# Normalized y on DVE and another order of POOL's work in a graph network kernel

## The chip, the cores and the metric

The kernel runs on one core of one Trainium2 chip. The metric is the device time of one execution in microseconds, as the median of several runs. The engines are TensorE (PE in the views, with its weight loads as PEld), VectorE (DVE), ScalarE (ACT), GpSimd (POOL) and SyncE (SP), which issues the DMAs.

## The reference

128 batches of 64 nodes with 256 features go through a layer norm with ReLU, a block of three graph attention layers (below), a second layer norm with ReLU and a last linear map with a sum of label biases. In each of the three layers:

```python
si = x @ attn_w[l, :d]; sj = x @ attn_w[l, d:]
scores = si[:, :, None] + sj[:, None, :] + attn_b[l]
scores = jnp.where(scores >= 0, scores, 0.2 * scores)
attn = softmax(jnp.where(mask, scores, -inf))
agg = jnp.einsum('bij,bjd->bid', attn, x)
h = layernorm(x + agg, g1[l], beta1[l])
ff = gelu(h @ W1[l] + b1[l]) @ W2[l] + b2[l]     # 256 -> 1024 -> 256
x = layernorm(h + ff, g2[l], beta2[l])
```

All outputs are float32. The kernel makes products of float32 accuracy from three float16 products each (high parts and remainders).

## The kernel before

The rows are 16 groups of 512 (R = 4 tiles of 128 rows). A unit is one group in one layer; there are 48 units, one per slot. The string ORDER (line 62) says which layer each slot works on; a group's next layer comes at least four slots after its last. The outer loop is `body(j)` over the slots, written once for each engine, and each engine runs its own list of instructions in that order. Names of units: `now` is unit j, `w` is j+1, `s` is j+2, `e` is j+3, `v` is j-1, `a2` and `a3` are j-2 and j-3. DVE, ACT and TensorE divide a slot further into C = 8 steps c, one for each chunk of 128 hidden features.

What one unit does, in order:

- As `s`: DVE computes the attention dots of x (line 852, four at c = 0 and four at c = 1), POOL spreads them to a diagonal (`diag`, 555), TensorE sums them into ps_t (1118), DVE makes scores, leaky, row_max and shifted (886 to 895), ACT the exp (725, with a table load), DVE normalizes (923 to 927).
- As `w`: TensorE turns the attention weights (1073), ACT copies them (704), TensorE mixes them with x (1090), which gives u in PSUM. DVE takes u's statistics (870) and at the end of c = 2 aggregates them to mean and variance (832 to 835). POOL computes `rstd` by a pow and `shift` = -mean * rstd (`scale_and_shift`, 538 and 540). ACT writes h, half before and half behind the gelu of c = 3 (673, 708), then h_hi (714); DVE writes h_lo (904) at c = 5. Two transposing DMAs bring both to `ht`. POOL computes hb = h * g1 (588) and then hb = hb + c1 (604), two buffers of it.
- As `now`: TensorE's first product of chunk c (1035) goes to one of three PSUM buffers, ACT applies gelu (681) and splits off act_hi (685), DVE act_lo (977, for chunk c-1 at the end of step c), and TensorE's second product (1048) follows three steps later. The first product of step c waits for act_lo of chunk c-3. The last three second products fall into the next slot.
- As `v`: DVE writes y = ps_f + hb (878) at c = 3 and takes its statistics (825); aggregated at the end of c = 3. POOL computes y's `rstd` and `shift`. ACT writes the normalized y into the same tile (`xn = y`, 730) at c = 5. POOL computes x = xn * g2 + beta2 (622, 626), which the dots of a later slot read. For a group's last layer the addend is `x_again`, the input loaded a second time, to which POOL has added beta2 (571).
- As `a2` and `a3`, after a group's last layer: the second layer norm (744, 748, 919), the label counts (694, 1103) and the last map (1135, 943).

POOL's list in `body(j)` before: enter(e) | diag of s | x_again of v | pow and shift of the last norm | pow and shift of u for w | hb's product for w | pow and shift of y for v | hb's sum for w | x for v.

The wait ahead of h on ACT, which the change leaves as it is, is that all products of earlier units are done:

```python
act.wait_ge(u_rstd, w.done(2, 2))
wait(act, hg_ready, w.done(R))      # R products for each unit before w
wait(act, h_lo_ready, w.done(1))
```

Of the kernel before, what the change touches and what calls it, by code (L numbers as in the profile page):

```python
# [32 lines left out]
ALU = mybir.AluOpType  # L33
# [87 lines left out]
def gnn_block(nc, x, adj, adjt_g, attn_w, attn_b, w1, b1, w2, b2, g1, g1_row, beta1, beta1_row, g2, beta2, wl, lab, out):  # L121
# [7 lines left out]
    with ctx:  # L129
# [249 lines left out]
        def upto(v, each):  # L379

            return v.done(each, each)
# [128 lines left out]
        def _(pool):  # L510
# [47 lines left out]
            def body(j):  # L558
# [5 lines left out]
                if j == -2:  # L564
                    enter(e)
                if v.ends():

                    g = v.group()
                    pool.wait_ge(x_again_loaded, g * 16 + 16)
                    for r in range(R):  # L570
                        nc.gpsimd.tensor_tensor(x_again[:, r, :], x_again[:, r, :], beta2_r[:, L - 1, :], ALU.add).then_inc(x_again_ready, 1)
                if a2.ends() and now.there():
# [7 lines left out]
                if j == -1:  # L580
                    spread_sums(s)
                    enter(e)
                    pool.wait_ge(rows_in, 16 * 5)
                if w.there():
                    pool.wait_ge(h_ready, w.done(R, R))
                    wait(pool, y_ready, upto(v, 2))
                    for r in range(R):
                        nc.gpsimd.tensor_tensor(hb[w.j % 2][:, r, :], h[:, r, :], g1_r[:, w.p, :], ALU.mult).then_inc(hg_ready, 1)  # L588
                if v.there():
                    pool.wait_ge(y_var, v.done(2, 2))  # L590
                    scale_and_shift(LN_Y, y_rstd, v.done(2, 1))
                if a2.ends() and not now.there():
# [3 lines left out]
                if j == -1:  # L596
# [3 lines left out]
                    pool.wait_ge(c1_ready, 1)  # L600
                if w.there():
                    pool.wait_ge(hg_ready, w.done(R, R))
                    for r in range(R):
                        nc.gpsimd.tensor_tensor(hb[w.j % 2][:, r, :], hb[w.j % 2][:, r, :], c1_r[:, w.p, :], ALU.add).then_inc(hb_ready, 1)  # L604
                if j < TURN and j == 1:

                    pool.wait_ge(rows_scaled, 2)
                if v.there():


                    if v.p < L - 1:
                        to, rest = xs[X_OF[v.following().j]], lambda r: beta2_r[:, v.p, :]

                        wait(pool, mixed, X_FREED[v.following().j] * 2)
                    else:
                        to, rest = x2[v.group() % 2], lambda r: x_again[:, r, :]
                        wait(pool, result_ready, (v.group() - 1) * 2)
                    for r in range(R):
                        if r in shared(v):
                            continue  # L620
                        pool.wait_ge(xn_ready, v.done(R, r + 1))
                        nc.gpsimd.tensor_tensor(to[:, r, :], xn[:, r, :], g2_r[:, v.p, :], ALU.mult).then_inc(xg_ready, 1)  # L622
                        pool.wait_ge(xg_ready, v.done(R, r + 1))
                        if v.p == L - 1 and r == 0:
                            pool.wait_ge(x_again_ready, (v.group() + 1) * R)
                        nc.gpsimd.tensor_tensor(to[:, r, :], to[:, r, :], rest(r), ALU.add).then_inc(x_ready, 1)  # L626

            program(body)

        @block.scalar  # L630
        def _(act):
# [32 lines left out]
            def body(j):  # L664
                a3, a2, v, now, w, s, e = (Unit(j + i) for i in (-3, -2, -1, 0, 1, 2, 3))
                for c in range(C):
# [51 lines left out]
                    if c == 4 and s.there():  # L718
# [4 lines left out]
                        for i in range(2):  # L723
                            rows = slice(i * N, (i + 1) * N)
                            nc.scalar.activation(expd[rows, :, rows], shifted[rows, :, :], ACT.Exp, bias=ln_sp[rows, :]).then_inc(exp_ready, 1)  # L725
                    if c == 5 and v.there():

                        act.wait_ge(y_rstd, v.done(2, 2))
                        for r in range(R):
                            nc.scalar.activation(xn[:, r, :], y[:, r, :], ACT.Identity, bias=shift[:, LN_Y, r:r + 1],  # L730
                                                 scale=rstd[:, LN_Y, r:r + 1]).then_inc(xn_ready, 1)
                    if c in (1, 2) and j not in (-2, -1):
# [33 lines left out]
        def _(dve):  # L766
# [59 lines left out]

            def aggregate(ln, mv_done, mv_value, var_done, eps=EPS, scale=1.0):

                for r in range(R):
                    nc.vector.bn_aggr(mv[:, ln, r, :], stats[:, ln, r, :]).then_inc(mv_done, 1)
                dve.wait_ge(mv_done, mv_value)
                nc.vector.tensor_scalar(var[:, ln, :], mv[:, ln, :, 1], eps, scale, ALU.add, ALU.mult).then_inc(var_done, 1)
                nc.vector.tensor_scalar(neg_mean[:, ln, :], mv[:, ln, :, 0], -1.0, None, ALU.mult).then_inc(var_done, 1)  # L835

            def body(j):
                a3, a2, v, now, w, s, e = (Unit(j + i) for i in (-3, -2, -1, 0, 1, 2, 3))
                for c in range(C):
# [60 lines left out]
                    if c == 5 and w.there():  # L900
# [3 lines left out]
                        nc.vector.scalar_tensor_tensor(out=h_lo[:, :, :], in0=h[:, :, :], scalar=SA, in1=h_hi[:, :, :],  # L904
                                                       op0=ALU.mult, op1=ALU.subtract).then_inc(h_lo_ready, 1)
                    if c == 5 and a2.ends() and a2.group() == G - 1:
                        dve.wait_ge(adjt_loaded, G * 32)
# [72 lines left out]
                    if tail_step:  # L980
                        aggregate(LN_Y, y_mv, v.done(R, R), y_var)
                    if mix_step:
# [204 lines left out]
```

## Time and profile before

| what | value |
|---|---|
| median of 3 runs | 1348.7 us (1348.41 to 1348.93) |
| the profiled execution's own time | 1348.55 us |
| its span | 1346.4 us |
| granted TensorE clock, mean | 0.99 |
| TensorE busy | 1271.3 us, 94% |
| DVE busy | 1109.9 us, 82% |
| ACT busy | 1061.1 us, 79% |
| POOL busy | 880.3 us, 65% |

The span is the time between the first and the last instruction that the profile shows; the execution's own time has 2.15 us more around it. A busy share is an average over the whole span. An engine's idle time costs nothing as long as no other engine waits for what it does next.

### The profile page before, as it was taken

The page shows a single profiled execution, that of the slowest core. Times are in us where ns is not written, and L with a number is a line of the kernel's source. Part 1 is how long each engine was busy: PE and PEld are TensorE (multiplying, and loading weights), DVE is VectorE, ACT ScalarE, POOL GpSimd, SP SyncE. Part 2 cuts the span into 40 slices and gives each one's busy share as a digit, 9 for nine tenths or more (in the row PEclk, how much of TensorE's full clock was granted, in tenths as well). Part 3 has the DMA queues.
Part 4 walks back from the last instruction along what each step waited for, and adds up shares of the span by engine and source line. Part 5 has one row for each costly group of instructions (what it writes and reads, how often), then busy time and mean ns, then how long its engine had stood idle before and what let it go on. Part 6 is the DMA issues. An engine that isn't in the chain of part 4 may idle for free.

```text
span 1346.4 us, 25112 instructions
## 1 busy us (share of the span) xinstructions
PE 1271.3 (94%) x8496; PEld 884.4 (66%) x8496; DVE 1109.9 (82%) x3242; ACT 1061.1 (79%) x1735; POOL 880.3 (65%) x1153
## 2 busy tenths in 40 slices
PE   5799999989999999999999999999999999999995
PEld 4576666666666667676676767767676776776663
DVE  6888888888888889888888988888988778878655
ACT  3777877878788878878887888788978877777883
POOL 2655765775666856776676667658775775676662
PEclk9899999999999999999999999999999999999997
DMA  8211211213223222231322213123220311211133
GB/s 278 40 48 32 37 48 32 62 33 56 60 48 80 59 56 52 36 75 28 64 59 55 52 27 82 32 55 87 56 52 17 70 34 32 46 26 32 40 86 102
DMA packets 177679, 76.28 MB, mean 57 GB/s; under 512 B 146128, under 2 KB 173840, under 8 KB 177552
## 3 DMA queue, kind: packets, MB, share of 16 engines
q1 hardware_dynamic: 177552, 74.69, 24.3%
q8 instruction: 67, 1.10, 0.3%
q14 instruction: 60, 0.49, 0.1%
HBM read 32.72 MB, written 8.39 MB: 31 GB/s over the span
## 4 chain that ended last, share of the span: by engine, by line
PE 40%; ACT 21%; DVE 16%; POOL 9%; issue 9%; DMA 3%; SPq 0%; ACTq 0%; POOLq 0%; DVEq 0%
PE ps_h L1035 15%; PE ps_f L1048 15%; ACT ps_h L681 5%; DVE dots_junk L852 5%; PE ps_a L1090 4%; DVE act_lo L977 4%; ACT y L730 3%; ACT L681 2%; ACT L725 2%; DMA stage<-in_x 2%; ACT act_hi L685 2%; DVE stats L870 2%; PE ps_a L1135 2%; POOL rstd L538 2%; PE ps_t L1073 1%
## 5 line engine op out<-in xcount | busy, mean ns | idle before, releaser
L1035 PE MATMUL ps_h<-ht,w_hi 128*128 128x512 f16 x1536 | 458.1, 380 | 21.3 <-DVE act_lo L977 15.2
L1048 PE MATMUL ps_f<-w_hi,act_hi 128*128 128x256 f16 x1536 | 419.2, 273 | 14.7 <-DVE y L878 14.0
L1048 PE MATMUL ps_f<-w_hi,act_lo 128*128 128x256 f16 x1536 | 419.2, 273 | 0.0
L1048 PE MATMUL ps_f<-w_lo,act_hi 128*128 128x256 f16 x1536 | 419.2, 273 | 0.0
L681 ACT ACTIVATE ps_h<-ps_h,b_f 128x512 f32<-128x512 f32 x384 | 251.2, 654 | 168.1 <-PE ps_h L1035 166.6
L977 DVE SCALAR_TENSOR_TENSOR act_lo<-ps_h,act_hi 128x512 f16<-128x512 f32 x384 | 263.5, 686 | 131.6 <-ACT act_hi L685 127.8
L588 POOL TENSOR_TENSOR hb<-h,g_r 128x256 f32<-128x256 f32 x192 | 192.2, 1031 | 180.2 <-ACT h L708 180.2
L1035 PE MATMUL ps_h<-ht,w_lo 128*128 128x512 f16 x768 | 291.6, 380 | 0.0
L685 ACT ACTIVATE act_hi<-ps_h 128x512 f16<-128x512 f32 x384 | 229.3, 597 | 12.2
L1035 PEld LDWEIGHTS ps_h<-ht,w_hi 128*128 128x128 f16 x1536 | 147.3, 98 | 136.2 <-DVE act_lo L977 24.0
L538 POOL TENSOR_TENSOR rstd<-var,half 128x4 f32<-128x4 f32 x128 | 134.2, 1048 | 118.2 <-DVE neg_mean L835 118.2
L1048 PEld LDWEIGHTS ps_f<-w_hi,act_hi 128*128 128x128 f16 x1536 | 150.6, 98 | 70.0 <-issue 23.7
L1048 PEld LDWEIGHTS ps_f<-w_lo,act_hi 128*128 128x128 f16 x1536 | 150.5, 98 | 51.1 <-issue 0.3
L1048 PEld LDWEIGHTS ps_f<-w_hi,act_lo 128*128 128x128 f16 x1536 | 150.5, 98 | 17.6
L604 POOL TENSOR_TENSOR hb<-hb,c_r 128x256 f32<-128x256 f32 x192 | 151.6, 819 | 0.2
L1035 PEld LDWEIGHTS ps_h<-ht,w_lo 128*128 128x128 f16 x768 | 75.2, 98 | 90.9 <-issue 0.6
L852 DVE CUSTOM_DVE_ANT_0 dots_junk<-xs,attn_r,attn_b_r 128x256 f32<-128x256 f32 x192 | 123.0, 641 | 10.0 <-POOL xs L626 7.8
L852 DVE CUSTOM_DVE_ANT_0 dots_junk<-xs,attn_r 128x256 f32<-128x256 f32 x192 | 124.6, 649 | 0.0
L626 POOL TENSOR_TENSOR xs<-xs,beta_r 128x256 f32<-128x256 f32 x128 | 101.0, 789 | 10.0
L730 ACT ACTIVATE y<-y,shift,rstd 128x256 f32<-128x256 f32 x192 | 99.1, 589 | 9.0 <-POOL shift L540 9.0
L622 POOL TENSOR_TENSOR xs<-y,g_r 128x256 f32<-128x256 f32 x128 | 104.9, 819 | 0.0
L1090 PE MATMUL ps_a<-xs,pt 128*128 128x256 f32 x384 | 94.4, 389 | 6.6 <-ACT pt L704 6.3
(105 smaller groups left out, 1917.5 us busy)
## 6 DMA issues: line engine op xcount, KB each, us to landing
x_in<-in_x SPq DMA_DIRECT2D x16, 512.0 KB, 4.6
stage<-in_x SPq DMA_DIRECT2D x16, 512.0 KB, 3.9
out<-stage SPq DMA_DIRECT2D x32, 256.0 KB, 2.2
stage<-in_w SPq DMA_DIRECT2D x6, 1024.0 KB, 7.9
adjt_in<-in_adj_t SPq DMA_DIRECT2D x32, 128.0 KB, 3.3
adj_in<-in_adj SPq DMA_DIRECT2D x16, 128.0 KB, 2.6
attn_r<-in_attn_w SPq DMA_DIRECT2D x1, 768.0 KB, 5.2
ht<-h_hi SPq DMA_TRANSPOSE x48, 3.1
```

The costliest lines, as they stand in the source:

```text
L538: nc.gpsimd.tensor_tensor(rstd[:, ln, :], var[:, ln, :], half[:, :], ALU.pow).then_inc(done, 1)
L588: nc.gpsimd.tensor_tensor(hb[w.j % 2][:, r, :], h[:, r, :], g1_r[:, w.p, :], ALU.mult).then_inc(hg_ready, 1)
L604: nc.gpsimd.tensor_tensor(hb[w.j % 2][:, r, :], hb[w.j % 2][:, r, :], c1_r[:, w.p, :], ALU.add).then_inc(hb_ready, 1)
L622: nc.gpsimd.tensor_tensor(to[:, r, :], xn[:, r, :], g2_r[:, v.p, :], ALU.mult).then_inc(xg_ready, 1)
L681: nc.scalar.activation(held[:, :], held[:, :], ACT.Gelu, bias=b1_f[:, now.p, c:c + 1], scale=1.0 / (SA * SW)).then_inc(act_ready, 1)
L685: nc.scalar.activation(act_hi[:, c % RING, :], held[:, :], ACT.Copy, scale=SA).then_inc(act_hi_ready, 1)
L730: nc.scalar.activation(xn[:, r, :], y[:, r, :], ACT.Identity, bias=shift[:, LN_Y, r:r + 1], scale=rstd[:, LN_Y, r:r + 1]).then_inc(xn_read ...
L852: nc.vector.tensor_tensor_reduce(dots_junk[:, i, :], xs[X_OF[s.j]][:, r, :], attn_r[:, s.p, i, :], 1.0 / SA, attn_b_r[:, s.p:s.p + 1] if i ...
L977: nc.vector.scalar_tensor_tensor(out=act_lo[:, chunk % RING, :], in0=ps_h[(of.j * C + chunk) % HELD][:, :], scalar=SA, in1=act_hi[:, chunk ...
L1035: mm = nc.tensor.matmul(ps_h[(v.j * C + c) % HELD][:, :], a[:, v.p, k, c * P:(c + 1) * P], ht[v.j % 2][:, b, :, k, :], start=(k == 0 and n ...
L1048: mm = nc.tensor.matmul(ps_f[r // 2][:, r % 2, :], a[:, c % RING, r * P:(r + 1) * P], b[:, v.p, c, :], start=(c == 0 and r % 2 == 0 and n ...
L1090: mm = nc.tensor.matmul(ps_a[r // 2][:, r % 2, :], pt[:, r, :], xs[X_OF[w.j]][:, r, :], start=True, stop=True)
```

## The change

- y's normalization moves from ACT to DVE, into step c = 5 behind h_lo: one tensor_scalar for each tile, (y - mean) * rstd, with mean and rstd as one number for each partition. So POOL computes only the pow for y, no shift, and DVE no negated mean.
- POOL's list in `body(j)` after: enter(e) | diag of s | pow and shift of the last norm | pow and shift of u for w | hb's product for now | x_again of v | pow of y for v | x for v | hb's sum for now. So hb of a unit is computed a slot later than before; DVE needs it at c = 3 of the slot after that. Nothing else is changed.

```diff
-                if v.ends():
-                    g = v.group()
-                    pool.wait_ge(x_again_loaded, g * 16 + 16)
-                    for r in range(R):
-                        nc.gpsimd.tensor_tensor(x_again[:, r, :], x_again[:, r, :], beta2_r[:, L - 1, :], ALU.add).then_inc(x_again_ready, 1)
...
-                if w.there():
-                    pool.wait_ge(h_ready, w.done(R, R))
-                    wait(pool, y_ready, upto(v, 2))
+                if now.there():
+                    pool.wait_ge(h_ready, now.done(R, R))
+                    wait(pool, y_ready, a2.done(2, 2))
                     for r in range(R):
-                        nc.gpsimd.tensor_tensor(hb[w.j % 2][:, r, :], h[:, r, :], g1_r[:, w.p, :], ALU.mult).then_inc(hg_ready, 1)
+                        nc.gpsimd.tensor_tensor(hb[now.j % 2][:, r, :], h[:, r, :], g1_r[:, now.p, :], ALU.mult).then_inc(hg_ready, 1)
+                if v.ends():
+                    g = v.group()
+                    pool.wait_ge(x_again_loaded, g * 16 + 16)
+                    for r in range(R):
+                        nc.gpsimd.tensor_tensor(x_again[:, r, :], x_again[:, r, :], beta2_r[:, L - 1, :], ALU.add).then_inc(x_again_ready, 1)
                 if v.there():
-                    pool.wait_ge(y_var, v.done(2, 2))
-                    scale_and_shift(LN_Y, y_rstd, v.done(2, 1))
+                    pool.wait_ge(y_var, v.done(1, 1))
+                    nc.gpsimd.tensor_tensor(rstd[:, LN_Y, :], var[:, LN_Y, :], half[:, :], ALU.pow).then_inc(y_rstd, 1)
...
-                if w.there():
-                    pool.wait_ge(hg_ready, w.done(R, R))
-                    for r in range(R):
-                        nc.gpsimd.tensor_tensor(hb[w.j % 2][:, r, :], hb[w.j % 2][:, r, :], c1_r[:, w.p, :], ALU.add).then_inc(hb_ready, 1)
...
+                if now.there():
+                    pool.wait_ge(hg_ready, now.done(R, R))
+                    for r in range(R):
+                        nc.gpsimd.tensor_tensor(hb[now.j % 2][:, r, :], hb[now.j % 2][:, r, :], c1_r[:, now.p, :], ALU.add).then_inc(hb_ready, 1)
...
-                    if c == 5 and v.there():
-                        act.wait_ge(y_rstd, v.done(2, 2))
-                        for r in range(R):
-                            nc.scalar.activation(xn[:, r, :], y[:, r, :], ACT.Identity, bias=shift[:, LN_Y, r:r + 1],
-                                                 scale=rstd[:, LN_Y, r:r + 1]).then_inc(xn_ready, 1)
...
+                    if c == 5 and v.there():
+                        dve.wait_ge(y_rstd, v.done(1, 1))
+                        for r in range(R):
+                            nc.vector.tensor_scalar(xn[:, r, :], y[:, r, :], mv[:, LN_Y, r, 0:1], rstd[:, LN_Y, r:r + 1],
+                                                    ALU.subtract, ALU.mult).then_inc(xn_ready, 1)
```

## Rows read from the trace of the kernel before

**Rows 1.** The page's first part: busy us (share), instructions.

```profile
PE 1271.3 (94%) x8496; PEld 884.4 (66%) x8496; DVE 1109.9 (82%) x3242; ACT 1061.1 (79%) x1735; POOL 880.3 (65%) x1153
```

**Rows 2.** Windows view: length, busy us of each engine, clock, DMA share, GB/s.

```profile
80.00:290.00 210.00, 198.19 (x1324) 136.17 (x1322) 178.30 (x498) 161.85 (x263) 141.43 (x176) 1.00 0.20 44
...
577.00:816.00 239.00, 234.06 (x1581) 162.83 (x1579) 204.34 (x591) 198.00 (x325) 165.20 (x215) 1.00 0.24 52
```

**Rows 3.** List of waits, whole span: total us, times, longest us.

```profile
POOL hb L588 <- ACT h L708: 180.2, 47, 6.8
...
DVE act_lo L977 <- ACT act_hi L685: 127.8, 98, 4.1
...
ACT h L673 <- POOL shift L540: 37.1, 23, 6.8
...
DVE dots_junk L852 <- POOL xs L626: 7.8, 11, 1.1
```

**Rows 4.** Chain of waits, an early slot: start us, us, engine, result, line.

```profile
206.36 1.03 POOL rstd L538
...
217.98 2.06 ACT y L730 x4
...
223.17 0.87 DVE dots_junk L852
...
227.25 0.39 DVE dots_junk L852
...
232.05 1.03 POOL rstd L538
```

**Rows 5.** Durations: minimum/median/maximum ns; the last is the page's group.

```profile
L588 POOL TENSOR_TENSOR hb<-h,g_r x192: 716/732/1772, 36.0 to 1279.9; 128x256 f32<-128x256 f32 x192
...
L936 DVE TENSOR_SCALAR off<-adj_f x16: 293/699/701, 8.1 to 1018.5; 128x256 f32<-128x256 f32 x16
...
L730 ACT ACTIVATE y<-y,shift,rstd 128x256 f32<-128x256 f32 x192 | 99.1, 589 | 9.0 <-POOL shift L540 9.0
```

**Rows 6.** Timeline of POOL, an early slot: start us, us.

```profile
210.88 3.82 POOL L588 TENSOR_TENSOR hb<-h,g_r 128x256 f32<-128x256 f32 x4 [3.22 <-ACT h L708]
...
215.89 3.23 POOL L604 TENSOR_TENSOR hb<-hb,c_r 128x256 f32<-128x256 f32 x4
...
225.56 0.79 POOL L626 TENSOR_TENSOR xs<-xs,beta_r 128x256 f32<-128x256 f32 x1
```

**Rows 7.** Timeline of ACT, middle: h's first half in four slots, y in one.

```profile
665.44 1.02 ACT L673 ACTIVATE h<-ps_a,shift,rstd 128x256 f32<-128x256 f32 x2 [0.28 <-POOL shift L540]
...
675.73 2.07 ACT L730 ACTIVATE y<-y,shift,rstd 128x256 f32<-128x256 f32 x4
677.70 0.63 ACT L681 ACTIVATE ps_h<-ps_h,b_f 128x512 f32<-128x512 f32 x1
...
692.60 1.00 ACT L673 ACTIVATE h<-ps_a,shift,rstd 128x256 f32<-128x256 f32 x2
...
719.36 1.00 ACT L673 ACTIVATE h<-ps_a,shift,rstd 128x256 f32<-128x256 f32 x2
...
744.97 1.02 ACT L673 ACTIVATE h<-ps_a,shift,rstd 128x256 f32<-128x256 f32 x2 [0.28 <-POOL shift L540]
```

**Rows 8.** Timeline of DVE, the middle slots.

```profile
655.17 0.93 DVE L852 CUSTOM_DVE_ANT_0 dots_junk<-xs,attn_r,attn_b_r 128x256 f32<-128x256 f32 x1 [1.10 <-POOL xs L626]
...
677.07 1.40 DVE L825 BATCH_NORM_STATS2 stats<-x_in 128x6 f32<-128x256 f32 x4
...
689.11 0.16 DVE L835 TENSOR_SCALAR neg_mean<-mv 128x4 f32<-128x4 f32 x1
...
699.23 0.70 DVE L936 TENSOR_SCALAR off<-adj_f 128x256 f32<-128x256 f32 x1
```

**Rows 9.** Timeline of TensorE, the first product of step 7.

```profile
701.78 0.59 PE L1035 MATMUL ps_h<-ht,w_hi 128*128 128x512 f16 x2
```

**Rows 10.** Timeline of POOL, middle: u's pow behind x_again.

```profile
690.50 1.01 POOL L538 TENSOR_TENSOR rstd<-var,half 128x4 f32<-128x4 f32 x1
```

More of the change, by code:

```diff
@@ L825, in statistics, with aggregate @@
                     nc.vector.bn_stats(stats[:, ln, r, :], of[:, r, :]).then_inc(done, 1)
-            def aggregate(ln, mv_done, mv_value, var_done, eps=EPS, scale=1.0):
+            def aggregate(ln, mv_done, mv_value, var_done, eps=EPS, scale=1.0, mean=True):
                 for r in range(R):
@@ L834, in aggregate @@
                 nc.vector.tensor_scalar(var[:, ln, :], mv[:, ln, :, 1], eps, scale, ALU.add, ALU.mult).then_inc(var_done, 1)
-                nc.vector.tensor_scalar(neg_mean[:, ln, :], mv[:, ln, :, 0], -1.0, None, ALU.mult).then_inc(var_done, 1)
+                if mean:
+                    nc.vector.tensor_scalar(neg_mean[:, ln, :], mv[:, ln, :, 0], -1.0, None, ALU.mult).then_inc(var_done, 1)
             def body(j):
@@ L980, in body @@
                     if tail_step:
-                        aggregate(LN_Y, y_mv, v.done(R, R), y_var)
+                        aggregate(LN_Y, y_mv, v.done(R, R), y_var, mean=False)
                     if mix_step:
```

## The prediction

> **What bounds the kernel now.** I read the page's busy shares first: TensorE is busy 94% of the span and no other engine over 82% [rows 1]. Such an average says nothing about a stage, so I cut the span into stretches with the windows view [rows 2]. Early (80 to 290 us, where one slot takes 25.7 us) TensorE is idle 11.8 of 210 us. In the middle (577 to 816 us, three slots in 79.5 us) it is idle 4.9 of 239 us, 0.55 us a slot. So in the middle TensorE sets the pace within 2%, and no relief of another engine can give back more than 0.55 us a slot; early it can give 1.4 (11.8 us in 8.2 slots).
>
> Next the chain of waits in one early slot [rows 4]. It holds hardly any matmul. It is a ring through three engines: DVE's u statistics, POOL's pow (206.36) and shift, ACT's h, h_hi, exp, gelu and y (217.98), DVE's act_lo and, in this slot, the split of a weight, the dots from 223.17 on, DVE's u statistics again, POOL's pow (232.05), h. It closes on itself in 25.69 us (232.05 - 206.36), which is that slot's time. This ring is the second bound, level with TensorE in the middle and above it early. The list of waits [rows 3] agrees: ACT waits 23 times for POOL's shift ahead of h. What sits on the ring, and what only hangs from it, decides this change.
>
> **Part 1: hb's product moves a slot and stands in front of h.** Before, POOL multiplies h by g1 after h is written; it waits 180.2 us in 47 waits for that h [rows 3] and nothing on the ring waits for it. After, in slot j POOL does u's pow and shift for unit j+1 and only then the four products that read the h of unit j. ACT's line 670 is unchanged: before it overwrites h it waits until the products of all units before w are done, and these now include the four just queued. So h starts not at the shift's end but four products later. Four products cost 3.82 us where DVE's h_lo ran beside them [rows 6]; the median one is 0.732 us [rows 5], and four of the same shape, hb's sum, take 3.23 us beside DVE's softmax work [rows 6]. At the new place DVE runs two short operations of the softmax with both operands in SBUF, so I take 3.3 us, between 2.8 (four medians, less their overlap) and 4.0. Behind ACT's wait are queued gelu(3), act_hi(3), the rest of h, h_hi and all that follows in ACT's order, and DVE and TensorE wait for these: it is on the ring in full, +3.3 us.
>
> **Part 2: y leaves ACT.** y's four instructions take 2.06 us on the ring [rows 4]; they start 1.97 us ahead of the next gelu (675.73, 677.70) [rows 7]. Taken away: -1.97 us a slot. The pow for y goes in front of x; its shift (0.2 us) and neg_mean (0.17 us, pitch 0.08) go, neither on the ring.
>
> **Part 3: four xn on DVE.** The only DVE instruction of this kind and size is the mask's tensor_scalar: 0.293 us at least and 0.699 in the median of its 16 executions [rows 5]; the one at 699.23 took 0.70 [rows 8]. xn runs right behind h_lo, while POOL starts on x as soon as the first xn lands: one at 0.3, three at about 0.6 us pitch, 2.1 us (0.9 if none collides, 2.8 if all do). DVE has waits for ACT's act_hi of 127.8 us in all [rows 3], 2.7 us a slot and in steps 5 to 7, so in a plain slot this hides. It does not in two of three middle slots. Where the next input's statistics (1.40 us, at 677.07) and two result instructions stand in steps 6 and 7 [rows 8], act_lo(6) ends 1.7 us later than ACT alone would make it; where the mask's two stand in step 5 (699.23) it ends 0.4 us later, and act_lo(4), which TensorE's first product of step 7 needs (701.78 in the trace, with no gap before it) [rows 9], comes at about 705.4, a stall of over 3 us that TensorE has to find elsewhere.
>
> The row shows 0.29 us against 0.70 us for the same mask instruction, so POOL and DVE do hold each other up [rows 5]. The Trainium skill, page "SBUF — State Buffer", section "Who interferes with whom", explains it: a tensor_scalar that uses both of DVE's ports, or a DVE instruction with two SBUF inputs, takes a port pair shared with GpSimd as an exclusive lock, so whichever starts second waits for the whole of the other. By that rule the trace agrees, and all of xn beside x would cost four times 0.70, 2.8 us, where the sum has 2.1. The page "Perfetto Trace Analysis", section "Optimizing Scalar/DVE Operations", speaks against the move in general: when DVE is saturated, it says, work may better go to Scalar. Here DVE is the busier one, 82% against 79%.
>
> **Part 4: POOL's order.** x no longer stands behind hb's sum, so by my placing it starts some 2 us earlier, and hb's sum goes last. Before, x ends at 226.3 and overlaps four dots, which then take 0.87 instead of 0.39 us (227.25) each [rows 4, 6]; 11 times the dots even wait for x, 7.8 us in all, once per three middle slots (655.17) [rows 3, 8]. After, x ends before the dots, but hb's sum (3.2 us) runs there instead and collides in the same way. Early that spares 0.5 us (one dot of four at 0.39); in three middle slots 1.4 (hb's sum is over when the late dots begin), 0.4 and, with the vanished wait of 1.1, 1.2 us. Behind hb's sum is queued POOL's diag, for which TensorE's spread waits: it is needed when the dots end, 2 us or more after hb's sum, so hidden. x_again goes behind u's pow: in one of three middle slots u's pow stood behind it and its DMA and ran at 690.50 although neg_mean started at 689.11 [rows 8, 10]; 1.2 us come off the ring there. Its 1.01 us and the shift's 0.3 end at 691.8, but h starts at 692.60 [rows 7], since ACT is still at the entry normalization; some 0.6 us of that, and an estimated 0.5 us at the last normalization in another slot, now hide under the new wait.
>
> **Sum.** Early slot: +3.3 - 1.97 - 0.5 is +0.8. Three middle slots, by the starts of h at 665.44, 692.60, 719.36 and 744.97 [rows 7]: +3 x 3.3, -3 x 1.97, -1.2 - 0.6 - 0.5 for x_again and ACT's hidden work, -1.4 - 0.4 - 1.2 for the dots, +1.7 + 0.4 for DVE's late act_lo: 9.9 - 5.9 - 2.3 - 3.0 + 2.1 = +0.8, or 0.27 a slot. Nine early slots at 0.8 give 7 us, 37 later ones at 0.27 give 10; the tail, where y's chain is in the open, saves about 1 (a shift and a shorter first xn). +16 us on the profiled execution's 1348.55 us (span 1346.4 and 2.15 around it), which stands 0.15 us under the median of 1348.7: about 1365 us.
>
> This is a small difference of large terms. Every 0.1 us in the product's four counts 4.6 us in the end. Product at 2.8 us: -23 us, 1342. Product at 4.0: +32. xn at 2.8: +0.7 us in the third to half of the slots where DVE is late, +11 to +16. The bad ends together reach 1410; the good ends, with the dots free as well, TensorE's content, 1324.
>
> **Rivals.**
> Relief wins (faster). The mechanism is the same ring with the sign turned: if four products and what DVE does to them cost under about 2.9 us, and the dots run free of hb's sum, the ring falls below TensorE's content and the kernel gains what TensorE idles: 0.5 us in 37 slots and 0.5 to 1 in nine early ones, 1348.6 - 18 - 7, about 1324; half of it, 1337, is likelier. For it: the median product is 0.732 us, the ring loses 1.97 us for certain. Against it: POOL's idle time before u's pow can't take the products, since they stand behind the pow; all of them fall between the shift and h. Chance 0.20.
> Port fights. xn, leaky, shifted, dots all collide with POOL, products take 3.8 us or more: +0.8 to +1.3 us a slot, 1385 to 1410. For it: the mask's tensor_scalar is at 0.70 us in the median already; against it: DVE's idle 2.7 us a slot. Chance 0.13.
> Cancel. All terms as above with the product at 3.0: within 0.2%, 1346 to 1351. Chance 0.07.
> Forecast: h late by the product, mostly paid back, 1351.5 to 1385. Chance 0.60.
>
> Within 0.2% is 2.7 us, about what a measurement of this kernel can tell from no change. Slower by more: 0.60 + 0.13 = 0.73; within: 0.07; faster: 0.20. The range 1342 to 1390 leaves out the better part of the faster case and most of the port fights.
>
> **What the changed profile should show.** POOL's hb product stands right behind u's shift with no wait for ACT's h, four in about 3.3 us; ACT's h waits in nearly all of 47 slots, and its releaser is the product, some 3 us after the shift. ACT's busy time falls by the 99.1 us of y's group [rows 5], DVE's rises by 50 to 125 (192 xn at 0.3 to 0.7 us, less 8 for neg_mean). The first xn is near 0.3 us, the others 0.6 to 0.7. TensorE waits for act_lo in steps 5 to 7 more than before. The dots no longer wait for POOL's x. If h does not wait for the product, or the four take 2.8 us, the forecast is wrong to the fast side; if xn's mean is 0.7 us and act_lo(4) holds up TensorE in every slot, to the slow side.

## The result: slower, and twice as much as forecast

| | before | after |
|---|---|---|
| median | 1348.7 us | 1381.1 us (1380.2 to 1385.2, 4 runs) |
| ratio to before | 1 | 1.0247, 95% interval 1.0226 to 1.0267 |
| profiled execution, its span | 1348.55, 1346.4 us | 1380.58, 1378.8 us |

The change costs 32.4 us where the forecast was 16 (1365). The sign came as predicted, and so did the new wait of h. The time lies in the range, but the size is off by a factor of two.

The page's first part, and the windows view of the same two stretches as in [rows 2], both after:

```profile
PE 1283.8 (93%) x8496; PEld 889.6 (65%) x8496; DVE 1204.2 (87%) x3386; ACT 975.4 (71%) x1543; POOL 836.5 (61%) x1105
```

```profile
80.00:290.00 210.00, 192.85 (x1253) 129.84 (x1251) 187.77 (x486) 141.49 (x219) 129.86 (x163) 0.98 0.19 44
577.00:816.00 239.00, 228.08 (x1530) 157.77 (x1528) 215.22 (x593) 177.31 (x281) 150.01 (x197) 0.99 0.25 52
```

Against [rows 1, 2]: ACT has lost 86 us (99 forecast) and DVE has gained 94 (50 to 125); TensorE is now idle 17 of 210 us early and 11 of 239 in the middle, where it was 12 and 5. No engine has become the bound; the ring turns more slowly.

List of waits after, whole span (total us, times, longest us):

```profile
POOL rstd L591 <- DVE var L829: 89.1, 45, 3.8
POOL xs L618 <- DVE y L906: 73.1, 32, 3.8
...
PE ps_h L1037 <- DVE act_lo L979: 59.4, 38, 3.9
ACT h L674 <- issue: 53.9, 31, 4.5
DVE act_lo L979 <- ACT act_hi L686: 32.8, 37, 3.7
ACT h L674 <- POOL hb L582: 21.6, 13, 3.0
```

The new wait of h is there: 44 times, 75 us (for 31 of them the profile names no releaser), where ACT waited 23 times for the shift [rows 3]. POOL no longer waits for h (180.2 us in [rows 3]) and the dots no longer wait for x. DVE's idle time ahead of act_lo, 127.8 us in [rows 3], is down to 32.8: xn now stands in that time. TensorE waits 59.4 us for act_lo, where it waited 15.2 before:

```profile
PE ps_h L1035 <- DVE act_lo L977: 15.2, 24, 1.6
```

Timeline of POOL after, one early slot (start us, us):

```profile
214.75 1.02 POOL L538 TENSOR_TENSOR rstd<-var,half 128x4 f32<-128x4 f32 x1 [2.61 <-DVE neg_mean L831]
215.84 0.20 POOL L540 TENSOR_TENSOR shift<-neg_mean,rstd 128x4 f32<-128x4 f32 x1
216.00 3.27 POOL L582 TENSOR_TENSOR hb<-h,g_r 128x256 f32<-128x256 f32 x4
...
225.40 0.76 POOL L618 TENSOR_TENSOR xs<-y,g_r 128x256 f32<-128x256 f32 x1 [3.78 <-DVE y L906]
...
231.75 4.31 POOL L627 TENSOR_TENSOR hb<-hb,c_r 128x256 f32<-128x256 f32 x4
```

The same slot on ACT, DVE and TensorE:

```profile
219.35 1.02 ACT L674 ACTIVATE h<-ps_a,shift,rstd 128x256 f32<-128x256 f32 x2 [3.99 <-issue]
```

```profile
224.85 2.26 DVE L906 TENSOR_SCALAR y<-y,mv,rstd 128x256 f32<-128x256 f32 x4
...
232.79 0.95 DVE L848 CUSTOM_DVE_ANT_0 dots_junk<-xs,attn_r,attn_b_r 128x256 f32<-128x256 f32 x1
233.67 0.94 DVE L848 CUSTOM_DVE_ANT_0 dots_junk<-xs,attn_r 128x256 f32<-128x256 f32 x1
```

```profile
227.76 0.60 PE L1037 MATMUL ps_h<-ht,w_hi 128*128 128x512 f16 x2 [2.28 <-DVE act_lo L979]
```

The shift ends at 216.04, the four products at 219.27, and h starts at 219.35. The products take the 3.3 us of the forecast. But the last line of POOL is not as forecast: hb's sum runs from 231.75 to 236.06 over all four dots, each of which takes 0.87 us to the next as in [rows 4], and it is itself stretched to 4.31 us.

Middle slots after: ACT's first half of h, then DVE.

```profile
658.11 1.02 ACT L674 ACTIVATE h<-ps_a,shift,rstd 128x256 f32<-128x256 f32 x2 [1.43 <-POOL hb L582]
...
684.05 1.02 ACT L674 ACTIVATE h<-ps_a,shift,rstd 128x256 f32<-128x256 f32 x2 [1.13 <-issue]
...
711.34 1.02 ACT L674 ACTIVATE h<-ps_a,shift,rstd 128x256 f32<-128x256 f32 x2 [0.75 <-issue]
```

```profile
655.51 1.02 DVE L886 SCALAR_TENSOR_TENSOR leaky<-score 128x256 f32<-128x256 f32 x1
656.56 0.42 DVE L889 TENSOR_REDUCE row_max<-leaky 128x4 f32<-128x256 f32 x1
...
663.61 2.26 DVE L906 TENSOR_SCALAR y<-y,mv,rstd 128x256 f32<-128x256 f32 x4
```

**Slot times.** Where the time went is best read from the starts of h_hi, one per unit, in each trace. All rows below are differences of such starts, in us; "triple" is the sum of three neighbouring slots of the repeating middle pattern, "tail" the span after the last start.

| kernel | to first | 9 early slots | 24 middle | 14 late | tail | a plain early slot | triple |
|---|---|---|---|---|---|---|---|
| before | 33.7 | 228.8 | 644.7 | 369.6 | 69.6 | 25.69 | 79.5 |
| after | 34.5 | 242.6 | 656.3 | 376.6 | 68.8 | 27.01 | 81.4 |
| after less before | +0.8 | +13.8 | +11.6 | +7.0 | -0.8 | +1.32 | +1.9 |
| forecast | 0 | +7 | the two together +10 | | -1 | +0.8 | +0.8 |

**The clock.** The forecast had no term for TensorE's granted clock. After the change it falls to its lower level (1.2 instead of 2.4 GHz, 0.5 of full speed) six times between 60 and 1300 us, where it did so once before. (Over the whole span the means are alike, 0.989 and 0.990, since the kernel before has longer such stretches at its start and in its tail.) One of the six, windows view and TensorE's timeline:

```profile
744.00:748.00 4.00, 1.72 (x14) 1.17 (x12) 3.85 (x6) 3.90 (x7) 2.08 (x3) 1.00 0.71 131
748.00:752.00 4.00, 3.79 (x10) 1.37 (x11) 3.39 (x6) 3.89 (x7) 3.77 (x6) 0.57 0.92 183
```

```profile
748.21 1.03 PE L1037 MATMUL ps_h<-ht,w_hi 128*128 128x512 f16 x2 [2.49 <-DVE act_lo L979]
```

TensorE has waited 2.49 us for act_lo, and the two matmuls behind the wait take 1.03 us instead of 0.60. The triple in which this falls takes 1.9 us more than its neighbours, and the slot of another such stretch, at 1161 us, takes 27.6 instead of 25.9 us. So a few of the 32.4 us come in this way, behind TensorE's longer waits; in the early slots no price of it can be read off.

### The profile page after: what moved, and what is told of

It is laid out like the page before. It is cut to its first block and busy times, and to the rows that moved or that the text cites. A ratio compares the mean times of both kernels' runs of the same rounds, so it can differ in the third digit from the quotient of the medians.

```text
span 1378.8 us, 25015 instructions
## 1 busy us (share of the span) xinstructions
PE 1283.8 (93%) x8496; PEld 889.6 (65%) x8496; DVE 1204.2 (87%) x3386; ACT 975.4 (71%) x1543; POOL 836.5 (61%) x1105
## 5 line engine op out<-in xcount | busy, mean ns | idle before, releaser
L1037 PE MATMUL ps_h<-ht,w_hi 128*128 128x512 f16 x1536 | 462.4, 383 | 63.2 <-DVE act_lo L979 59.4
L979 DVE SCALAR_TENSOR_TENSOR act_lo<-ps_h,act_hi 128x512 f16<-128x512 f32 x384 | 262.1, 685 | 37.8 <-ACT act_hi L686 32.8
L538 POOL TENSOR_TENSOR rstd<-var,half 128x4 f32<-128x4 f32 x80 | 84.6, 1058 | 194.2 <-DVE neg_mean L831 187.5
L627 POOL TENSOR_TENSOR hb<-hb,c_r 128x256 f32<-128x256 f32 x192 | 160.8, 867 | 0.1
L582 POOL TENSOR_TENSOR hb<-h,g_r 128x256 f32<-128x256 f32 x192 | 143.2, 777 | 0.0
L618 POOL TENSOR_TENSOR xs<-y,g_r 128x256 f32<-128x256 f32 x128 | 95.4, 746 | 73.1 <-DVE y L906 73.1
L591 POOL TENSOR_TENSOR rstd<-var,half 128x4 f32<-128x4 f32 x48 | 59.8, 1245 | 89.2 <-DVE var L829 89.1
L848 DVE CUSTOM_DVE_ANT_0 dots_junk<-xs,attn_r,attn_b_r 128x256 f32<-128x256 f32 x192 | 110.0, 573 | 2.8 <-DMA attn_b_r<-in_attn_b 2.7
L848 DVE CUSTOM_DVE_ANT_0 dots_junk<-xs,attn_r 128x256 f32<-128x256 f32 x192 | 111.4, 580 | 0.0
L906 DVE TENSOR_SCALAR y<-y,mv,rstd 128x256 f32<-128x256 f32 x192 | 106.9, 618 | 1.1 <-POOL rstd L591 1.1
```

Source lines behind the costliest of these rows:

```text
L538: nc.gpsimd.tensor_tensor(rstd[:, ln, :], var[:, ln, :], half[:, :], ALU.pow).then_inc(done, 1)
L582: nc.gpsimd.tensor_tensor(hb[now.j % 2][:, r, :], h[:, r, :], g1_r[:, now.p, :], ALU.mult).then_inc(hg_ready, 1)
L627: nc.gpsimd.tensor_tensor(hb[now.j % 2][:, r, :], hb[now.j % 2][:, r, :], c1_r[:, now.p, :], ALU.add).then_inc(hb_ready, 1)
L848: nc.vector.tensor_tensor_reduce(dots_junk[:, i, :], xs[X_OF[s.j]][:, r, :], attn_r[:, s.p, i, :], 1.0 / SA, attn_b_r[:, s.p:s.p + 1] if i ...
L906: nc.vector.tensor_scalar(xn[:, r, :], y[:, r, :], mv[:, LN_Y, r, 0:1], rstd[:, LN_Y, r:r + 1], ALU.subtract, ALU.mult).then_inc(xn_ready, 1)
L979: nc.vector.scalar_tensor_tensor(out=act_lo[:, chunk % RING, :], in0=ps_h[(of.j * C + chunk) % HELD][:, :], scalar=SA, in1=act_hi[:, chunk ...
```

## The experiments

Each kernel was timed against the kernel before on the same chip in three rounds. The theories: the ring is paced through ACT, whose h is late by the product (A in the texts below); or DVE's xn holds act_lo, and TensorE with it (B, and C for both at once); or the parts only work together. "The product" and "the sum" are hb's.

**The order alone**: the new POOL list, y still on ACT (its shift included).

```diff
-                    nc.gpsimd.tensor_tensor(rstd[:, LN_Y, :], var[:, LN_Y, :], half[:, :], ALU.pow).then_inc(y_rstd, 1)
+                    scale_and_shift(LN_Y, y_rstd, v.done(2, 1))
```

> POOL's new order alone; y stays on ACT with its shift. Theory A (the product in front of h is the cost, y's departure from ACT only paid it back): the ring keeps y's 1.97 us and takes the four products, measured 2.8 us each slot in the kernel after, less 0.5 to 1 us for freer dots: +1.5 to +2 us in 46 slots, 1415 to 1440 us. Theory B (xn on DVE is the cost, since TensorE's waits for act_lo rose from 15.2 to 59.4 us): without xn on DVE the order alone is within 15 us of before, under 1364 us.

Measured 1501.6 us, ratio 1.113 (1.111 to 1.114), more than either theory allowed. Its waits:

```profile
POOL xs L618 <- ACT y L731: 253.6, 32, 8.7
...
ACT h L674 <- issue: 121.7, 31, 7.1
```

With h late, ACT's y is late too, and POOL, which no longer has the sum to do in that time, waits for it up to 8.7 us a slot and then does the sum behind x, into the next slot's work. Moving y to DVE is what makes the new order bearable.

**xn on DVE alone**, with the change's lines for xn, in the POOL order of before (so y's pow stands behind hb's product):

```diff
-                    scale_and_shift(LN_Y, y_rstd, v.done(2, 1))
+                    nc.gpsimd.tensor_tensor(rstd[:, LN_Y, :], var[:, LN_Y, :], half[:, :], ALU.pow).then_inc(y_rstd, 1)
```

> xn on DVE alone, POOL's old order (hb's product behind h, hb's sum in front of x). Theory A: the ring loses 1.97 us of ACT and gains nothing, so the kernel is faster than before, 1325 to 1340 us. Theory B: DVE's steps 5 to 7 hold act_lo(4) and act_lo(6) back as in the kernel after, 1370 us or more.

Measured 1462.6 us, ratio 1.083 (1.081 to 1.085).

```profile
PE ps_h L1036 <- DVE act_lo L978: 114.9, 37, 6.3
DVE y L905 <- POOL rstd L591: 88.2, 46, 3.0
```

DVE stands still at xn because POOL's pow comes behind four products that wait for h; act_lo behind it is late for TensorE. Theory A, which had this kernel faster than before, had left that pow out. **The same with y's pow ahead of hb's product** (the last line of that diff moved up):

> Run two (xn on DVE alone, old order, 1462.6 us) with one thing moved: y's pow stands ahead of hb's product instead of behind it. In run two DVE waits 88.2 us for that pow and xn then collides with hb's sum (3.0 us for four). If this pow behind the product is what made run two slow: 1350 to 1385 us. If it is xn on DVE itself: over 1430 us.

Measured 1370.7 us, ratio 1.017 (1.015 to 1.018): the place of one pow was worth 92 us of those 114. A part of the 92 is the clock: in the middle (577 to 816 us) it is 0.96 with the pow behind the products and 1.00 with it ahead. Still, a plain early slot takes 26.4 us, 0.7 more than before: y has left ACT, but product and sum now run between y's pow and x, and x, late, falls over the dots again.

**The product moved out of the way**: the changed kernel with hb's product ahead of u's pow, behind diag.

```diff
+                if now.there():
+                    pool.wait_ge(h_ready, now.done(R, R))
+                    wait(pool, y_ready, a2.done(2, 2))
+                    for r in range(R):
+                        nc.gpsimd.tensor_tensor(hb[now.j % 2][:, r, :], h[:, r, :], g1_r[:, now.p, :], ALU.mult).then_inc(hg_ready, 1)
                 if a2.ends() and now.there():
                     g = a2.group()
...
-                if now.there():
-                    pool.wait_ge(h_ready, now.done(R, R))
-                    wait(pool, y_ready, a2.done(2, 2))
-                    for r in range(R):
-                        nc.gpsimd.tensor_tensor(hb[now.j % 2][:, r, :], h[:, r, :], g1_r[:, now.p, :], ALU.mult).then_inc(hg_ready, 1)
```

> The kernel after with one thing moved: hb's product for now stands ahead of u's pow, behind diag, in POOL's idle time (2 to 3.7 us before the pow). Theory A: h no longer waits for the product (it starts at the shift's end again), 1325 to 1345 us. Theory B: nothing to gain but what the product held, over 1365 us.

Measured 1335.7 us, ratio 0.990 (0.988 to 0.991): 45 us faster than the change, 13 faster than before. POOL's timeline of it:

```profile
220.11 0.61 POOL L555 TENSOR_TENSOR diag<-delta,s_ij 128x256 f32<-128x256 f32 x1 [1.60 <-DVE s_ij L848]
220.68 2.77 POOL L570 TENSOR_TENSOR hb<-h,g_r 128x256 f32<-128x256 f32 x4
223.63 1.02 POOL L538 TENSOR_TENSOR rstd<-var,half 128x4 f32<-128x4 f32 x1 [0.17 <-DVE neg_mean L831]
```

The products fit into the time in which POOL waits for u's statistics; u's pow starts 0.17 us behind neg_mean. A plain early slot takes 24.1 us, 2.9 less than in the change.

**The same with y on ACT**, as in the first experiment:

> As the run before, with y back on ACT: only the order is new and the product is out of h's way. Both theories: near before; A: 1335 to 1350 us, since x_again and hb's sum no longer stand in front of u's pow and x but y is on the ring; B the same. It tells how much of run three is y's place: A says y on ACT costs 10 us or more against it, B says y on ACT is 20 us or more better than on DVE.

Measured 1385.7 us, ratio 1.027 (1.025 to 1.028), 36 us above the range expected. With the product out of the way y on DVE is worth 50 us, and with it in front of h 120 us (1501.6 against 1381.1): no part of the change has a price of its own.

**xn behind act_lo(4)** in step 5, in the changed kernel and in the one with the product moved:

```diff
-                    if c == 5 and v.there():
-                        dve.wait_ge(y_rstd, v.done(1, 1))
-                        for r in range(R):
-                            nc.vector.tensor_scalar(xn[:, r, :], y[:, r, :], mv[:, LN_Y, r, 0:1], rstd[:, LN_Y, r:r + 1],
-                                                    ALU.subtract, ALU.mult).then_inc(xn_ready, 1)
...
+                    if c == 5 and v.there():
+                        dve.wait_ge(y_rstd, v.done(1, 1))
+                        for r in range(R):
+                            nc.vector.tensor_scalar(xn[:, r, :], y[:, r, :], mv[:, LN_Y, r, 0:1], rstd[:, LN_Y, r:r + 1],
+                                                    ALU.subtract, ALU.mult).then_inc(xn_ready, 1)
                     if tail_step:
```

> The kernel after with DVE's four xn moved from in front of act_lo(4) to behind it, still in step 5; hb's product still in front of h. Theory C (the ring now closes through DVE's h_lo and xn, act_lo(4) and TensorE's first product of step 7: h is late by 2.8 us and xn adds 2.2 us on the way to TensorE; both have to be there): TensorE's waits for act_lo, 59.4 us in the kernel after, fall by half or more, 1345 to 1365 us. Theory A (only the ring over ACT counts, h late by the product): xn isn't on it, 1378 to 1386 us.

> Run three (product ahead of u's pow, 1335.7 us) with xn behind act_lo(4) as well. Theory C: with h early, act_lo(4) has slack in plain slots, so 0 to 10 us better, 1325 to 1336 us. Theory A: no change, 1334 to 1338 us.

Measured 1377.3 us, ratio 1.021 (1.020 to 1.023), and 1323.0 us, ratio 0.9815 (0.980 to 0.983). The first is just under theory A's range, the second under both ranges, and it beats both kernels. TensorE's waits for act_lo fall from 59.4 to 39.2 us in the first, but h's waits rise from 75 to 106, and only 3.8 us are left of the gain. With h on time xn's place is worth 12.7 us. 1323.0 us is where the prediction put TensorE's content, 1324.

**The sum ahead of x**, with the product ahead of u's pow and, as in the change, in front of h:

```diff
+                if now.there():
+                    pool.wait_ge(hg_ready, now.done(R, R))
+                    for r in range(R):
+                        nc.gpsimd.tensor_tensor(hb[now.j % 2][:, r, :], hb[now.j % 2][:, r, :], c1_r[:, now.p, :], ALU.add).then_inc(hb_ready, 1)
                 if j < TURN and j == 1:
                     pool.wait_ge(rows_scaled, 2)
...
-                if now.there():
-                    pool.wait_ge(hg_ready, now.done(R, R))
-                    for r in range(R):
-                        nc.gpsimd.tensor_tensor(hb[now.j % 2][:, r, :], hb[now.j % 2][:, r, :], c1_r[:, now.p, :], ALU.add).then_inc(hb_ready, 1)
```

> Run three (1335.7 us) with hb's sum put back ahead of x, as before the change. If the sum behind x is what frees the dots and x (part four of the prediction): x ends 3 us later and the dots wait or collide, +10 to +30 us, 1346 to 1366 us. If the sum's place is a matter of indifference once the product is out of the way: 1334 to 1338 us.

> The changed kernel (1381) with hb's sum put back in front of x; hb's product stays between u's shift and h, y stays on DVE. It prices the relief of the dots that part 4 of the prediction counted. Theory 1 (the sum behind x helps as in the other order, where it was worth 23 us): about 1404. Theory 2 (with h late, the dots collide with POOL either way, so the place of the sum is worth nothing): 1378 to 1386. The prediction's own terms (0.5 us early, 3.0 in three middle slots) would give 1381 + 4 + 37 = 1422.

Measured 1358.8 us, ratio 1.008 (1.006 to 1.009), and 1393.2 us, ratio 1.032 (1.030 to 1.034). With the product ahead of the pow the sum's new place is a gain of 23 us. In the change it is a gain of 12 us, between the two theories, where the forecast's terms made it 41; and early it is a loss: nine early slots take 239.2 us with the sum ahead, 242.6 with it behind. The dots of an early slot with the sum ahead:

```profile
230.80 0.94 DVE L848 CUSTOM_DVE_ANT_0 dots_junk<-xs,attn_r,attn_b_r 128x256 f32<-128x256 f32 x1
231.68 0.41 DVE L848 CUSTOM_DVE_ANT_0 dots_junk<-xs,attn_r 128x256 f32<-128x256 f32 x1
232.02 0.47 DVE L848 CUSTOM_DVE_ANT_0 dots_junk<-xs,attn_r,attn_b_r 128x256 f32<-128x256 f32 x1
```

One dot of four meets POOL's x, against four that meet the sum in the change.

**The sum behind diag**, a slot later, ahead of u's pow, so that POOL has nothing beside the dots:

```diff
+                if v.there():
+                    pool.wait_ge(hg_ready, v.done(R, R))
+                    for r in range(R):
+                        nc.gpsimd.tensor_tensor(hb[v.j % 2][:, r, :], hb[v.j % 2][:, r, :], c1_r[:, v.p, :], ALU.add).then_inc(hb_ready, 1)
                 if a2.ends() and now.there():
                     g = a2.group()
```

> The changed kernel with hb's sum put a slot later, behind POOL's diag and ahead of u's pow, so that nothing of POOL runs beside the four dots of the early slots. They should take 0.39 instead of 0.87 us, 1.9 us less in all; the sum (3.2 us) then ends some 0.7 to 1.2 us behind u's neg_mean and holds up u's pow by that. Theory 1 (the dots' collision with hb's sum is on the ring and is what the forecast missed): 0.7 to 1.2 us less a slot, 1330 to 1350. Theory 2 (the collision only moves, from the dots to u's statistics and the wait ahead of u's pow): 1375 to 1400.

Measured 1355.0 us, ratio 1.004 (1.003 to 1.006). POOL and DVE:

```profile
205.24 2.77 POOL L569 TENSOR_TENSOR hb<-hb,c_r 128x256 f32<-128x256 f32 x4
208.19 1.02 POOL L538 TENSOR_TENSOR rstd<-var,half 128x4 f32<-128x4 f32 x1 [0.18 <-DVE neg_mean L831]
```

```profile
225.95 0.47 DVE L848 CUSTOM_DVE_ANT_0 dots_junk<-xs,attn_r,attn_b_r 128x256 f32<-128x256 f32 x1
226.36 0.41 DVE L848 CUSTOM_DVE_ANT_0 dots_junk<-xs,attn_r 128x256 f32<-128x256 f32 x1
```

The dots are at 0.4 us, the sum takes 2.77 instead of 4.31 us, and u's pow is not held up. A plain early slot takes 25.05 instead of 27.01 us. The late product is still in front of h here, and yet 26 of the change's 32 us are gone, less than theory 1 had and more than theory 2. From the sum ahead of x (1393.2) to the sum behind diag (1355.0) is 38 us: a relief of that size can be had, but the change's order delivers 12 of it. That 38 is close to the 41 of the forecast is chance, since the forecast booked less than free dots.

**A fifth product** (of two equal inputs, into a tile that nobody reads) **and two of the four ahead of the pow**. The first one's edit; the second splits the loop over r at 2:

```diff
+                    nc.gpsimd.tensor_tensor(fifth[:, :], g1_r[:, now.p, :], g1_r[:, now.p, :], ALU.mult).then_inc(fifth_done, 1)
                     for r in range(R):
```

> The changed kernel with a fifth product of POOL (g1 by g1 into a tile that nobody reads) in front of the four, between u's shift and h: 0.73 to 0.8 us more on that stretch and nothing else. Theory 1 (the stretch is on the ring in full in every slot): 46 x 0.75 = +35, about 1416. Theory 2 (in two slots of three TensorE or DVE's late act_lo sets the pace and takes up part of it): about +18, 1399.

> The changed kernel with two of the four products of hb ahead of u's pow, behind diag, and two left behind the shift: the stretch in front of h is 1.6 us shorter. Both ends are known, 1381 with four behind and 1336 with none. Theory 1 (every 0.1 us of it counts the same): half of the 45 us, 1358. Theory 2 (the pace is set by the ring only above TensorE's content, so the first 1.6 us given back count in full and the second only in part): 46 x 1.6 would be 74 us, so most of the 45, 1336 to 1348.

Measured 1413.3 us, ratio 1.047 (1.045 to 1.048), and 1343.2 us, ratio 0.995 (0.993 to 0.997). Both are as one of the two theories had it. With no product in front of h (1335.7), this makes four points of one curve:

| products in front of h | time | 9 early | 24 middle | 14 late |
|---|---|---|---|---|
| 0 | 1335.7 | 219.8 | 643.8 | 367.9 |
| 2 | 1343.2 | 229.4 | 642.1 | 365.7 |
| 4 (the change) | 1381.1 | 242.6 | 656.3 | 376.6 |
| 5 | 1413.3 | 248.9 | 675.3 | 384.0 |

Early every product counts, 0.5 to 0.75 us a slot for each. In the middle and late slots the first two cost nothing, the next two 0.3 and 0.4 us a slot for each, the fifth 0.8 and 0.5 (it takes 0.57 us to the next). A part of the fifth's price is the clock again, 0.977 in the mean against 0.989: in a triple without a stretch at the lower level it costs 0.67 us a slot. With two, ACT's h waits for nothing in the middle:

```profile
663.36 1.00 ACT L677 ACTIVATE h<-ps_a,shift,rstd 128x256 f32<-128x256 f32 x2
...
690.90 1.00 ACT L677 ACTIVATE h<-ps_a,shift,rstd 128x256 f32<-128x256 f32 x2
```

**The late product alone**, in the kernel before: y on ACT, the sum ahead of x. x_again goes behind u's pow with it, as in the change, which the lines below leave out.

```diff
-                if w.there():
-                    pool.wait_ge(h_ready, w.done(R, R))
+                if now.there():
+                    pool.wait_ge(h_ready, now.done(R, R))
...
-                        nc.gpsimd.tensor_tensor(hb[w.j % 2][:, r, :], h[:, r, :], g1_r[:, w.p, :], ALU.mult).then_inc(hg_ready, 1)
+                        nc.gpsimd.tensor_tensor(hb[now.j % 2][:, r, :], h[:, r, :], g1_r[:, now.p, :], ALU.mult).then_inc(hg_ready, 1)
```

> The kernel before with one thing of the change done: hb's product a slot later, between u's shift and h (x_again behind it, and hb's sum, still in front of x, for the same unit). y stays on ACT with its shift, nothing is added to DVE. Theory 1 (part 1 of the prediction: the stretch in front of h is on the ring in full, +3.3 us a slot, and here nothing is given back): 1349 + 46 x 3.3 = 1500. Theory 2 (the product's price is small while the ring stands under TensorE's content or other waits take it up; the +113 of the order alone came from x waiting for y on ACT with hb's sum behind it): 1400 to 1430. From the known pairs, sum moved ahead of x costs 12 to 23 us where y is on DVE; if it costs as much here, it is 1513 to 1525.

Measured 1436.7 us, ratio 1.064 (1.062 to 1.066), a little above theory 2.

```profile
222.94 1.02 POOL L538 TENSOR_TENSOR rstd<-var,half 128x4 f32<-128x4 f32 x1 [2.61 <-DVE neg_mean L837]
224.04 0.20 POOL L540 TENSOR_TENSOR shift<-neg_mean,rstd 128x4 f32<-128x4 f32 x1
224.19 3.28 POOL L582 TENSOR_TENSOR hb<-h,g_r 128x256 f32<-128x256 f32 x4
```

A plain early slot takes 28.78 us, +3.1: part 1 of the prediction, almost in full. A triple takes 84.9 to 86.3, on average 85.4: +5.9, where the forecast's terms for this edit are 9.9 for the product less 2.3 for x_again and ACT's hidden work, +7.6. Over the kernel they are 152 less 28, 123 us; the price is 88. From here the sum behind x, with y still on ACT, costs another 65 us (1501.6).

## Why the sign was right and the size was not

**Part 1, the product's cost: right in length, too large in worth.** Four products take 3.2 to 3.3 us at the new place, h starts 0.08 us behind the last one, and early the slot pays it: +3.1 us alone. In the middle a triple pays 5.9 us, of 7.6 forecast together with x_again.

**Part 2, y off ACT: early more than booked.** 27.01 - 25.69 is 1.32 us, just 3.3 - 1.97, but that is chance. The runs between the two kernels take it apart: +3.1 for the late product alone (28.78), -2.9 for y on DVE (25.9 with the sum still ahead of x), +1.1 for the sum behind x (27.01). Why y's leaving gives 2.9 us and not the 1.97 of its instructions, no run shows by itself; in an early slot of the late product alone POOL's x also waits 4.7 us for ACT's y.

**Part 3, xn: right within 0.2 us.** Four take 2.26 us (2.1 forecast), though not as one at 0.3 and three at 0.6: 100 of the 192 take 0.40 to 0.41 us and 92 take 0.81 to 0.89. TensorE's waits for act_lo rose as forecast. What they cost, 2.1 us a triple or 26 in all by the forecast, is the term with the least behind it: xn behind act_lo(4) gives back 3.8 us in the change. What the part did not see is a cost of DVE's softmax beside the product in the middle: leaky takes 1.02 us there, where its median before was 0.425 (minimum, median, maximum ns in the trace before):

```profile
L890 DVE SCALAR_TENSOR_TENSOR leaky<-score x48: 424/425/744, 16.5 to 1244.5; 128x256 f32<-128x256 f32 x48
```

Early it takes 0.43 beside the same products, and two of them are at 0.95 to 0.98 instead.

The dots tell the same: 0.41 and 0.47 us with POOL still, 0.94 beside its sum, which itself grows from 2.77 to 4.31 us for four. The Trainium skill, "SBUF — State Buffer", section "Who interferes with whom", has a DVE instruction with two SBUF inputs contend with a GpSimd instruction that reads SBUF, and tensor_reduce never. By that rule the trace agrees: leaky, with two inputs, is stretched in the middle, and row_max right behind it, a tensor_reduce beside the same products, stays at 0.42 us.

**Part 4, POOL's order: early there is no relief.** The prediction had x end ahead of the dots and the sum, 3.2 us long, run over three of the four. Placed from u's pow, x does end 3 us earlier (17.0 us behind it, from 231.75 and 214.75; before it was 20.0 [rows 4, 6]). But the sum is stretched by the dots as they are by it: with 3.2 us it would have been over at 235.0 and spared the fourth dot (235.4), with 4.31 it is not. So the 0.5 us a slot did not come, and against the sum ahead of x, where three of the four dots are free, the new place costs 1.1.

**The sum: the step that failed.** Two runs stand between before and after, one piece apart each: the late product alone (1436.7), then y on DVE as well (1393.2, the change with the sum ahead of x), then the sum behind x (1381.1). Beside them the forecast's terms for the same pieces, in us:

| piece | kernel: forecast, measured | plain early slot | triple |
|---|---|---|---|
| product late, x_again behind u's pow | +123, +88 | +3.3, +3.1 | +7.6, +5.9 |
| y on DVE | -66, -44 | -2.0, -2.9 | -3.8, -3.5 |
| sum behind x | -41, -12 | -0.5, +1.1 | -3.0, -0.5 |
| all | +16, +32 | +0.8, +1.3 | +0.8, +1.9 |

Each piece is worth less than booked, and the one that missed by the largest part is the relief of the dots, part 4's last term: 12 of 41 us, and early a loss. That the time still lies in the range is luck, as errors of +29, +22 and -35 us offset one another. The prices also hold for this order of pieces only: y's move is worth 50 us, and the sum's 23, with the product out of h's way.

In the middle the dots' own time fell as booked. DVE's time in dots within one triple, before and after:

```profile
664.50:744.10 79.60, 14.74 (x48) 1.00 0.23 52
```

```profile
661.30:742.80 81.50, 12.51 (x48) 1.00 0.26 51
```

With the vanished wait of 1.1 that is 3.3 us (3.0 forecast). Yet the sum's new place bought the triple only 0.5 us (81.9 with it ahead of x, 81.4 in the change), and over the kernel 12 us. Part of it is that the collision only moves: with the sum ahead of x, the dots are shorter still, and xn pays. The page's group of xn, after and with the sum ahead:

```profile
L906 DVE TENSOR_SCALAR y<-y,mv,rstd 128x256 f32<-128x256 f32 x192 | 106.9, 618 | 1.1 <-POOL rstd L591 1.1
```

```profile
L906 DVE TENSOR_SCALAR y<-y,mv,rstd 128x256 f32<-128x256 f32 x192 | 140.3, 790 | 1.1 <-POOL rstd L591 1.1
```

The rest, as far as the runs show it, is how the prediction added: every length at full price. A length that is shortened counts only until something else is last, and one that is added counts only from there; the four points above show it for the product. For y and the sum it is a reading, as no run gives them in two sizes. "Every 0.1 us in the product's four counts 4.6 us" is roughly so early and fails elsewhere: the first two products, some 1.6 us, cost 7.5 us in all and not 74, the next two 38, and the fifth 32. So the forecast was too high for the product (123 us against 88) and too high by more for what gives it back (107 against 56), and the difference of the two was forecast at half its size. A few us of it are the clock, which the sum did not have.

The Trainium skill's page "Perfetto Trace Analysis", section "Optimizing Scalar/DVE Operations", which says that with DVE saturated it may make sense to offload work to Scalar, was weighed against the move. This case went the other way: with the product ahead of u's pow the move to DVE is worth 50 us, with DVE busy 90% of the span. The likely reason is that y left the part of the ring that runs through ACT.

**The rivals.** "Relief wins" needed products under 2.9 us and did not come; its other condition, dots free of the sum, met alone brings the change to 1355, and products out of h's way bring it to 1335.7. "Port fights" is part of the truth (the sum at 4.31, leaky at 1.02), but its products at 3.8 us were not seen.

What stays open is which of DVE's and ACT's instructions takes over in the middle at two products; no run took a single one of them out. Nor did a run hold the clock while it changed a wait. That the third slot of a triple stays at 27.1 to 27.5 us before, in the change and with none or two products in front of h suggests that something else than h paces it.

## What to carry to other kernels

Place the moved work on the clock of the new order, waits included, before a collision is called relieved: the helper engine's work that moves behind another piece lands where that piece now ends, not where it ended. Put work for which nobody waits into the stretch where its engine waits for the ring (here behind diag, 2.6 us idle): the same four products, moved from behind a pow to ahead of it, are 45 us. Price such a term with two or three sizes rather than one, as its worth is a curve with a flat part. And where a change makes TensorE wait longer, look at the granted clock behind the waits.

## What the runs showed of the hardware

A tensor_scalar of 128x256 float32 in SBUF with mean and factor taken from SBUF, one for each partition, takes 404 ns at least, where the mask's takes 293 ns [rows 5] (minimum, median, maximum ns in the trace after):

```profile
L906 DVE TENSOR_SCALAR y<-y,mv,rstd x192: 404/409/886, 89.2 to 1354.3; 128x256 f32<-128x256 f32 x192
```

The times fall into two groups with nothing between: 100 at 404 to 411 ns and 92 at 810 to 886. All of the slow ones run beside an instruction of POOL, and so do half of the fast ones. A POOL product whose inputs are one and the same tile took 0.61 us (the fifth product, 48 times), the others about 0.73.
